# Two-adapter groups: the mixing product from stacked high and low parts, and one branch per block

## The chip, the core and the metric

The kernel runs on one core of one Trainium2 chip. The metric is the device time of one execution in microseconds (us). Before the change three runs gave 1155.87, 1155.98 and 1156.59 us, median 1155.98.

Engines: PE (TensorE, the matrix engine), DVE (VectorE), ACT (ScalarE), POOL (GpSimd), and SP, which here only issues DMAs. Memory on the chip is SBUF (128 partitions) and PSUM (eight banks, the targets of matrix products).

## The reference, cut to what matters

128 sequences of 32 tokens with 512 features pass through two layers. Both choose weights per sequence by an index; the second one, where the change lies, is:

```
gate = x1 @ W_gate.T + (x1 @ A_gate[id].T) @ B_gate[id].T * 0.5      # F = 1376 channels, rank 16
up   = x1 @ W_up.T   + (x1 @ A_up[id].T)   @ B_up[id].T   * 0.5
act  = silu(gate) * up
down = act @ W_down.T + (act @ A_down[id].T) @ B_down[id].T * 0.5
gates = softmax(down @ Wr.T)                                         # 4 experts
mix  = sum_e 2 * gates[e] * ((down @ A[e].T) @ Bm[e].T)              # rank 8 each
out  = x1 + (down @ W.T + b) + mix
```

`id` is `itok_B_2_6`, drawn from 2 to 6, so five of the sixteen adapters occur.

## The kernel before, in words

A first phase (about the first 230 us) folds weights and computes the first layer. Among other things it folds `W_down` with the 548 columns of router, expert A and `W` (`w2`), and the down adapters' B parts with the same 548 columns (`b2_dram`). The second phase is a loop over NG = 16 groups of GB = 8 sequences, sorted by adapter, so GT = 256 tokens per group in two tiles of 128. A group whose eight sequences use at most two adapters is a *pair group* (`is_pair`), and PE, ACT and DVE take a shorter path for it by branches (on PE the helper `by_kind`, L727 to L732).

Within a group the 1376 channels are FB = 11 blocks `f`. For each block PE computes `base(g, f)` (24 products of 256 columns: high times high, high times low and low times high parts of float32 in the format F32R, for gate and up and four chunks of features), `lora_b(g, f)` (two products in a pair group, six otherwise), and `down(g, f - 2)` (12 products of up to 306 columns into four banks that collect the whole group). ACT applies silu and splits off the high part of the result, DVE multiplies and forms the low part. Each engine has its own instruction list in program order; they are tied by semaphores.

When a group g - 1 is complete, its remainder, the *post* steps, is woven into the blocks of group g (`PE_POST`, `ACT_POST`, `DVE_POST`, L65, give the block at which a step stands):

- at f = 0, DVE `keep_sums` (L1492) masks the down adapters' sums into `comb`, and takes the rest of the sums into `xo`;
- PE post 0 (f = 2) transposes `comb` into a bank, ACT post 0 copies it to `td_t`, PE post 1 (f = 3) multiplies it by the first 36 columns of `b2`;
- DVE post 2 and 4 with ACT post 3 compute the softmax and write the gated expert part into `comb`;
- PE post 4 (f = 5, L838 to L841) transposes `comb` again, ACT post 4 (f = 5, L1080) copies it to `comb_t`;
- PE post 5 (f = 6, L842 to L846), the *mixing product*, multiplies the 97 rows of `comb_t` (64 for adapters, 32 for experts, a row of ones for the bias) by the 512 other columns of `b2`, in plain float32, once for each tile;
- DVE post 6 (f = 7) adds the result to `xo`, and SP stores it.

Fifteen of the mixing products so stand inside the loop, at f = 6 of groups 1 to 15. That of the last group stands behind the loop, where all seven steps follow one another.

SP loads, for every group, the adapter rows of `b2` (`load_b2`, L429) once the mixing product before has been done (`mix_done`), in one list with all the other loads and stores.

Of the kernel before, what the change touches and what calls it, by code (L numbers as in the profile page):

```python
# [32 lines left out]
P = 128  # L33
# [23 lines left out]
CW = DR + E1 * R1 + 1  # L57
# [7 lines left out]
PE_POST, ACT_POST, DVE_POST = {2: 0, 3: 1, 5: 4, 6: 5}, {2: 0, 4: 3, 5: 4}, {4: 2, 5: 4, 7: 6}  # L65
# [13 lines left out]
K_END = K_HI + 1  # L79


def constants():
# [19 lines left out]
    c[:, K_HI] = i // TAIL != 1  # L102
    return c
# [29 lines left out]
def adaln_ffn_program(nc, d, out):  # L133
    ctx = ExitStack()
    with ctx:
# [3 lines left out]
        def dram(name, shape):  # L139
# [32 lines left out]
        b_sign = Z.place("b_sign", [P, NG], F32)  # L172
        x0 = Z.at
# [76 lines left out]
        td_t = Y.place("td_t", [DR, GT], F32)  # L250
# [23 lines left out]
        ad = X.place("ad", [P, GB, FB, R], F32)  # L274
        agu_hi = X.place("agu_hi", [P, KC * 2, GB, R], F32R)
        agu_lo = X.place("agu_lo", [P, KC * 2, GB, R], F32R)

# [47 lines left out]
            sem(n) for n in ("comb_transposed", "comb_t_ready", "mix_done", "out_ready"))  # L325
        out_stored = [sem(f"out_stored{k}") for k in range(2)]
# [24 lines left out]
        def tails(tables, agu):  # L351

            rows = agu[:, :, :].rearrange("p b (c q r) -> p q c b r", c=KC, q=2)
            return [(t[:, :, FW[0]:P].rearrange("p c (s r) -> p c s r", s=2), rows[:, q, :, 4:6, :]) for q, t in enumerate(tables)]

# [21 lines left out]
        def _(sp):  # L377
# [50 lines left out]
            def load_b2(g, loras):  # L428
                wait(sp, mix_done, 2 * g)  # L429
                for j in range(GB):  # L430
                    rows = (j % SPT) * R
                    sp.dma_start(b2[rows:rows + R, j // SPT, :], b2_dram[bass.ds(loras[j] * R, R), :]).then_inc(b2_loaded, 16)
# [141 lines left out]
            for u in range(2):  # L574
                sp.dma_start(b2[DR:CW, u, LP:W2C], d["bm"]).then_inc(b2_loaded, 16)
# [20 lines left out]
        def _(pe):  # L596
# [175 lines left out]
            def lora_b(g, f):  # L772
# [8 lines left out]
                def add(pair):  # L781
                    terms = ((b_x[k], t_x),) if pair else ((b_hi[k], t_hi), (b_hi[k], t_x), (b_x[k], t_hi))
                    rows = 3 * TAIL if pair else P
                    for q in range(2):
                        for n, (b, t) in enumerate(terms):
                            last = pe.matmul(dst[0:FW[f], q * GT:(q + 1) * GT], b[0:rows, q, 0:FW[f]], t[0:rows, q, :], start=False,  # L786
                                             stop=(q == 1 and n == len(terms) - 1), skip_group_check=True)
                    last.then_inc(gu_done, 1)

                by_kind(g, add)  # L790

            def down(g, f, first, tiles=(0, 1)):
# [12 lines left out]
                def tables(pair):  # L805
                    for u in tiles:
                        a_hi, a_lo = (x[f % 3][0:w, u * P:(u + 1) * P] for x in (act_hi, act_lo))
                        for lhs, table in ((a_hi, w2_hi), (a_hi, w2_lo), (a_lo, w2_hi)):
                            for h in range(2):

                                a, b = 0, HALF
                                if pair and u == h:
                                    a, b = (DR // 2, HALF) if u == 0 else (0, HALF - DR // 2)
                                c0 = u * DR + h * HALF
                                last = pe.matmul(bank[2 * u + h][:, a:b], lhs, table[0:w, f, c0 + a:c0 + b],  # L815
                                                 start=(f == 0 and table is w2_hi and lhs is a_hi),
                                                 stop=(f == FB - 1 and lhs is a_lo))
# [811 lines left out]
```

## Time and profile before

| | |
|---|---|
| median of three runs | 1155.98 us |
| profiled execution, its own time | 1156.09 us |
| its span, first to last instruction | 1154.2 us |
| PE busy | 1108.9 us, 96% of the span |
| PE loading weights (beside PE) | 1048.6 us, 91% |
| DVE busy | 519.8 us, 45% |
| ACT busy | 437.0 us, 38% |
| share of the chain that ended last on PE | 88% |
| of that: base L752, down L815, mixing L845 | 43%, 25%, 3% |

How to read it: products on PE overlap, so the length of one row is not what it costs; the distance between the starts of consecutive rows is. In a timeline row the first number is the start in us from the start of the span, the second the length, `xN` how many equal instructions are merged into the row, and the bracket at the end the idle time before it and who ended it. A float32 product appears as two matmul instructions.

### The profile page before, as it was taken

How to read it: one execution, taken by the hardware profiler on the slowest of the kernel's cores; microseconds unless marked ns; L12 is line 12 of the kernel's file. 1: busy time of each engine (PE TensorE's matmuls, PEld its weight loads, DVE VectorE, ACT ScalarE, POOL GpSimd, SP SyncE). 2: the span in 40 equal slices, each digit the busy share in tenths (PEclk: the TensorE clock that was granted, in tenths of full speed). 3: DMA queues.
4: the chain of work that ended last, by engine and by line, in shares of the span. 5: the costliest groups of instructions: out<-in, count | busy, mean ns of one | idle time of the engine just before them, and what ended most of it. 6: DMA issues, size and time to landing. Idle time of an engine off the chain costs nothing.

```text
span 1154.2 us, 26378 instructions
## 1 busy us (share of the span) xinstructions
PE 1108.9 (96%) x7996; PEld 1048.6 (91%) x7997; DVE 519.8 (45%) x1505; ACT 437.0 (38%) x1230; POOL 4.6 (0%) x12
## 2 busy tenths in 40 slices
PE   6999899678999999999999999999999999999997
PEld 6788668478999999999999999999999999999996
DVE  5465554534535343434353444343435353444442
ACT  4333322334434334334343434242434343334432
POOL 0000000000000000000000000000000000000000
PEclk9999999888999999999999999999999999999998
DMA  7431786343332222223232323222222223232311
GB/s 287 169 134 51 227 258 195 124 111 104 77 86 75 69 74 74 72 69 79 67 87 61 84 56 87 62 80 64 78 71 71 71 72 78 71 74 71 79 27 28
DMA packets 118601, 108.94 MB, mean 94 GB/s; under 512 B 53648, under 2 KB 89744, under 8 KB 117562
## 3 DMA queue, kind: packets, MB, share of 16 engines
q1 hardware_dynamic: 110378, 88.61, 27.8%
q10 hardware_dynamic: 6928, 12.76, 2.9%
q0 software_dynamic: 1152, 5.64, 1.7%
q8 instruction: 94, 1.54, 0.6%
q14 instruction: 49, 0.40, 0.1%
HBM read 86.04 MB, written 20.88 MB: 93 GB/s over the span
## 4 chain that ended last, share of the span: by engine, by line
PE 88%; SPq 4%; DMA 4%; issue 2%; DVE 1%; ACT 1%; DVEq 0%; ACTq 0%
PE bank L752 43%; PE bank L815 25%; PE bank L599 4%; PE bank L786 4%; PE bank L601 4%; PE bank L600 4%; DMA x_sorted<-x1o 3%; PE bank L845 3%; DMA bdn<-in_b_down 1%; PE bank L722 1%; SPq L399 1%; PE bank L834 1%; SPq L389 1%; SPq L407 1%; SPq L426 1%
## 5 line engine op out<-in xcount | busy, mean ns | idle before, releaser
L1530 DVE TENSOR_TENSOR sg<-sg,bank 128x256 f32<-128x256 f32 (+1 forms) x176 | 73.7, 419 | 322.4 <-ACT sg L1100 322.4
L752 PE MATMUL bank<-xt_hi,wg_hi 128*128 128x256 f32 x704 | 199.9, 284 | 2.8 <-DVE wu_lo L1142 1.9
L1100 ACT ACTIVATE sg<-bank 128x256 f32<-128x256 f32 (+1 forms) x176 | 67.5, 384 | 352.4 <-PE bank L786 352.4
L752 PE MATMUL bank<-xt_hi,wu_lo 128*128 128x256 f32 x704 | 199.8, 284 | 0.0
L752 PE MATMUL bank<-xt_hi,wu_hi 128*128 128x256 f32 x704 | 199.8, 284 | 0.0
L752 PE MATMUL bank<-xt_lo,wu_hi 128*128 128x256 f32 x704 | 199.7, 284 | 0.0
L752 PE MATMUL bank<-xt_lo,wg_hi 128*128 128x256 f32 x704 | 199.7, 284 | 0.0
L752 PE MATMUL bank<-xt_hi,wg_lo 128*128 128x256 f32 x704 | 199.6, 284 | 0.0
L815 PE MATMUL bank<-w_hi,act_hi 128*128 128x274 f32 (+1 forms) x704 | 165.7, 317 | 0.2 <-ACT act_hi L885 0.2
L815 PE MATMUL bank<-w_hi,act_lo 128*128 128x274 f32 (+1 forms) x704 | 152.2, 297 | 0.0
L815 PE MATMUL bank<-w_lo,act_hi 128*128 128x274 f32 (+1 forms) x704 | 152.0, 298 | 0.0
L752 PEld LDWEIGHTS bank<-xt_hi,wg_hi 128*128 128x128 f32 x704 | 135.1, 192 | 3.4 <-issue 2.3
L752 PEld LDWEIGHTS bank<-xt_hi,wu_lo 128*128 128x128 f32 x704 | 135.5, 192 | 0.0
L752 PEld LDWEIGHTS bank<-xt_hi,wu_hi 128*128 128x128 f32 x704 | 135.5, 192 | 0.0
L752 PEld LDWEIGHTS bank<-xt_lo,wu_hi 128*128 128x128 f32 x704 | 135.5, 192 | 0.0
L752 PEld LDWEIGHTS bank<-xt_hi,wg_lo 128*128 128x128 f32 x704 | 134.9, 192 | 0.0
L752 PEld LDWEIGHTS bank<-xt_lo,wg_hi 128*128 128x128 f32 x704 | 134.8, 192 | 0.0
L815 PEld LDWEIGHTS bank<-w_hi,act_hi 128*128 128x128 f32 (+1 forms) x704 | 113.4, 190 | 11.1 <-issue 9.5
L815 PEld LDWEIGHTS bank<-w_lo,act_hi 128*128 128x128 f32 (+1 forms) x704 | 114.7, 190 | 0.0
L815 PEld LDWEIGHTS bank<-w_hi,act_lo 128*128 128x128 f32 (+1 forms) x704 | 114.6, 190 | 0.0
L885 ACT ACTIVATE act_hi<-sg 128x256 fp32r<-128x256 f32 (+1 forms) x176 | 73.5, 418 | 66.9 <-DVE sg L1530 66.9
L1443 DVE SCALAR_TENSOR_TENSOR b_x<-b_hi,b_sign,bst 128x256 fp32r<-128x256 f32 (+1 forms) x176 | 83.7, 476 | 22.9 <-ACT b_hi L885 21.2
(204 smaller groups left out, 1540.5 us busy)
## 6 DMA issues: line engine op xcount, KB each, us to landing
bst<-in_b_gu SPq DMA_DIRECT2D x128, 92.0 KB, 2.9
bst<-in_b_gu SPq DMA_DIRECT2D x128, 80.0 KB, 2.7
xs<-in_x SPq DMA_DIRECT2D x136, 64.0 KB, 2.3
x_sorted<-x1o ACTq DMA_DIRECT2D x34, 256.0 KB, 2.4
agu<-in_a_gu SPq DMA_DIRECT2D x128, 64.0 KB, 1.8
xo<-x_sorted SPq DMA_DIRECT2D x128, 64.0 KB, 1.8
out<-xo SPq DMA_DIRECT2D x124, 64.0 KB, 1.6
ad<-in_a_down SPq DMA_DIRECT2D x128, 48.0 KB, 1.8
```

The costliest lines, as they stand in the source:

```text
L389: sp.dma_start(agu[:, j, :], d["a_gu"][loras[j]]).then_inc(agu_loaded, 16)
L599: pe.matmul(dst, lhs[0], rhs[0], start=start, stop=False)
L600: pe.matmul(dst, lhs[0], rhs[1], start=False, stop=False)
L601: return pe.matmul(dst, lhs[1], rhs[0], start=False, stop=stop)
L752: return pe.matmul(dst[:, q * GT:(q + 1) * GT], w[k][:, c, cols], (xt_hi, xt_lo)[m][:, c, :], start=(at == 0), stop=False, skip_group_chec ...
L786: last = pe.matmul(dst[0:FW[f], q * GT:(q + 1) * GT], b[0:rows, q, 0:FW[f]], t[0:rows, q, :], start=False, stop=(q == 1 and n == len(terms ...
L815: last = pe.matmul(bank[2 * u + h][:, a:b], lhs, table[0:w, f, c0 + a:c0 + b], start=(f == 0 and table is w2_hi and lhs is a_hi), stop=(f ...
L845: pe.matmul(m_bank[u][:, :], comb_t[:, u * P:(u + 1) * P], b2[:, u, LP:W2C], start=True, stop=True)\
L885: return act.activation(dst, src, ACT.Copy)
L1100: act.activation(sg[k][0:FW[f], :], gu_bank[k][0:FW[f], 0:GT], ACT.Silu).then_inc(silu_done, 1)
L1443: dve.scalar_tensor_tensor(b_x[k][:, :, 0:FW[f]], b_hi[k][:, :, 0:FW[f]].bitcast(F32), b_sign[:, bass.ds(g, 1)], bst[h][:, :, c0:c0 + FW[f ...
L1530: dve.tensor_tensor(s, s, gu_bank[k][0:FW[f], GT:2 * GT], ALU.mult).then_inc(mul_done, 1)
```

## The change

In a pair group the adapter part of `b2` has, for both tiles, the same two adapters. So the rows are arranged anew: rows 0 to 31 two adapters, 32 to 63 the experts, 64 the ones, 65 a second bias row, 66 to 97 the two places that only groups of more adapters use. (`comb_at`, `C_G`, `C_ONE`, `C_I`, and CW is 98 for 97.) The mixing product of a pair group is then done in F32R. `mw[0]` holds the high parts of the 64 rows of `b2` (with bias) and under them their low parts, `mc[0]` the high part of `comb` twice, `mw[1]` high parts again and `mc[1]` the low part of `comb`: two F32R products of 512 columns for each tile in place of one float32 product. New for that:

- ACT post 1 (f = 3) copies 66 x 512 elements of `b2` to `mw[0]`; DVE post 1 (f = 4, behind post 2) makes `mw[1]` and the low rows of `mw[0]` by two operations of 512 columns; for the last group both stand at f = 9 of that group itself;
- ACT post 4 (f = 5) reads `is_pair`, branches, and copies two times 64 x 256 in place of once 97 x 256; DVE post 5 (f = 6) makes `mc[1]`;
- PE post 5 waits for these and branches on the kind of the group;
- `keep_sums` writes `comb` by four operations of 32 columns for two of 64; a few constants are set at the end of group 0, SP loads the bias row two more times before group 0's `b2`.

Apart from that, `lora_b`, the post steps and `down` of one block, which each held a branch of their own, go into one branch (`rest`), with both kinds of the group written out in it.

```diff
-PE_POST, ACT_POST, DVE_POST = {2: 0, 3: 1, 5: 4, 6: 5}, {2: 0, 4: 3, 5: 4}, {4: 2, 5: 4, 7: 6}
+PE_POST, ACT_POST, DVE_POST = {2: 0, 3: 1, 5: 4, 6: 5}, {2: 0, 3: 1, 4: 3, 5: 4}, {4: (2, 1), 5: (4,), 6: (5,), 7: (6,)}
...
# PE
                 elif at == 5:
                     pe.wait_ge(comb_t_ready, h + 1)
-                    for u in range(2):
-                        pe.matmul(m_bank[u][:, :], comb_t[:, u * P:(u + 1) * P], b2[:, u, LP:W2C], start=True, stop=True)\
-                            .then_inc(mix_done, 1)
+                    pe.wait_ge(mc_lo_ready, h + 1)
+                    pe.wait_ge(mw_ready, h + 1)
+
+                    def mix(pair):
+                        for u in range(2):
+                            cols = slice(u * P, (u + 1) * P)
+                            if pair:
+                                pe.matmul(m_bank[u][:, :], mc[0][:, cols], mw[0][:, :], start=True, stop=False)
+                                last = pe.matmul(m_bank[u][:, :], mc[1][:, cols], mw[1][0:C_ONE + 2, :], start=False, stop=True)
+                            else:
+                                last = pe.matmul(m_bank[u][:, :], comb_t[:, cols], b2[:, u, LP:W2C], start=True, stop=True)
+                            last.then_inc(mix_done, 1)
+
+                    by_kind(h, mix)
...
-                    lora_b(g, f)
-                    if not first and f in PE_POST:
-                        post(g - 1, PE_POST[f])
-                    if f == FB - 1 and not last:
-                        transpose_x1(g + 1, (g + 1) % 2, (g + 1) // 2)
-                    down(g, f - 2, first)
-                down(g, FB - 2, first, [0])
+                    def rest(pair):
+                        lora_b(g, f, pair)
+                        if not first and f in PE_POST:
+                            post(g - 1, PE_POST[f])
+                        if f == FB - 1 and not last:
+                            transpose_x1(g + 1, (g + 1) % 2, (g + 1) // 2)
+                        down(g, f - 2, first, pair)
+                        if f == FB - 1:
+                            down(g, FB - 2, first, pair, [0])
+                    by_kind(g, rest)
...
# ACT
+                elif at == 1:
+                    act.wait_ge(b2_loaded, 16 * GB * (h + 1) + 64)
+                    wait(act, mix_done, 2 * h)
+                    if not isinstance(h, int) or h < NG - 1:
+                        act.wait_ge(lora_a_done, h + 2)
+                    copy(mw[0][0:C_ONE + 2, :], b2[0:C_ONE + 2, 0, LP:W2C]).then_inc(mw_hi_ready, 1)
...
                 elif at == 4:
+                    act.reg_load(act_pair, is_pair[0:1, bass.ds(h, 1)])
+                    with act.If_eq(act_pair, 0):
+                        act.wait_ge(comb_transposed, h + 1)
+                        copy(comb_t[:, :], m_bank[1][0:CW, 0:GT])
                     act.wait_ge(comb_transposed, h + 1)
-                    copy(comb_t[:, :], m_bank[1][0:CW, 0:GT]).then_inc(comb_t_ready, 1)
+                    copy(mc[0][0:C_ONE, :], m_bank[1][0:C_ONE, 0:GT])
+                    copy(mc[0][C_ONE:P, :], m_bank[1][0:C_ONE, 0:GT]).then_inc(comb_t_ready, 1)
...
# DVE
+                if at == 1:
+                    dve.wait_ge(mw_hi_ready, h + 1)
+                    dve.scalar_tensor_tensor(mw[1][0:C_ONE + 2, :], mw[0][0:C_ONE + 2, :].bitcast(F32), bias_sign[0:C_ONE + 2, 0:1],
+                                             b2[0:C_ONE + 2, 0, LP:W2C], ALU.mult, ALU.add).then_inc(mw_bias_ready, 1)
+                    dve.wait_ge(mw_bias_ready, h + 1)
+                    lo(mw[0][C_ONE:P, :], b2[0:C_ONE, 0, LP:W2C], mw[0][0:C_ONE, :]).then_inc(mw_ready, 1)
+                elif at == 5:
+                    dve.wait_ge(comb_t_ready, h + 1)
+                    lo(mc[1][0:C_ONE, :], m_bank[1][0:C_ONE, 0:GT], mc[0][0:C_ONE, :]).then_inc(mc_lo_ready, 1)
```

On PE at block f = 6 of group 1 the list read, from the last product of the part for groups of more adapters in `lora_b` (L786) over the mixing product (L845) to the first ones of `down` (L815):

```order
L786 MATMUL bank<-t_hi,b_x_151 128x256
L731 UNCONDITIONAL_BRANCH
L845 MATMUL bank<-b_127,comb_t 128x512 [waits comb_t_ready]
L845 MATMUL bank<-b_127,comb_t 128x512
L729 COMPARE_AND_BRANCH [waits act_hi_ready,act_lo_ready,ad_lo_ready,ad_hi_ready]
L815 MATMUL bank<-w_hi,act_hi_135 128x274
L815 MATMUL bank<-w_hi,act_hi_135 128x306
```

and now reads, from the branch of the block over `lora_b` of a pair group (L799), the mixing product's own branch and its two kinds (L858 and L859, L861) to `down` (L824):

```order
L744 COMPARE_AND_BRANCH
L799 MATMUL bank<-t_x,b_x_152 128x256 [waits b_x_ready,b_hi_ready]
L799 MATMUL bank<-t_x,b_x_152 128x256
L744 COMPARE_AND_BRANCH [waits mw_ready,mc_lo_ready,comb_t_ready]
L858 MATMUL bank<-mw_162,mc_164 128x512
L859 MATMUL bank<-mw_163,mc_165 128x512
L858 MATMUL bank<-mw_162,mc_164 128x512
L859 MATMUL bank<-mw_163,mc_165 128x512
L744 UNCONDITIONAL_BRANCH
L861 MATMUL bank<-b_128,comb_t 128x512 x2
L746 UNCONDITIONAL_BRANCH
L824 MATMUL bank<-w_hi,act_hi_136 128x274 [waits act_hi_ready,act_lo_ready,ad_lo_ready,ad_hi_ready]
```

The wait for the mixing product's operands has moved from the product to the branch ahead of it and names two more semaphores; the branch ahead of `down` is gone.

On ACT at f = 5 of group 1 the list read, from the table load of the next silu over the silu (`sg`), the high part (`act_hi`) and the copy of the transposed `comb` to the next `b_hi`:

```order
L1100 ACT_TABLE_LOAD [waits act_lo_ready]
L1100 ACTIVATE sg_141<-bank 128x256 [waits gu_done]
L331 REGISTER_ALU
L885 ACTIVATE w_hi<-ad 128x64 [waits down_done]
L885 ACTIVATE w_hi<-ad 128x64
L885 ACTIVATE act_hi_136<-sg_141 128x256 [waits down_done,mul_done]
L885 ACTIVATE comb_t<-bank 97x256 [waits comb_transposed]
L885 ACTIVATE b_hi_148<-bst_157 128x256 [waits gu_done]
```

and now reads, from the second of the two `w_hi` on:

```order
L913 ACTIVATE w_hi<-ad 128x64
L913 ACTIVATE act_hi_137<-sg_142 128x256 [waits down_done,mul_done]
L1117 ISA
L1117 TENSOR_LOAD is_pair
L1118 COMPARE_AND_BRANCH
L913 ACTIVATE comb_t<-bank 98x256 [waits comb_transposed]
L1118 UNCONDITIONAL_BRANCH
L913 ACTIVATE mc_164<-bank 64x256 [waits comb_transposed]
L913 ACTIVATE mc_164<-bank 64x256
L913 ACTIVATE b_hi_149<-bst_158 128x256 [waits gu_done]
```

Between `act_hi` and the next `b_hi` there are now a load of `is_pair` into a register, a branch that a pair group takes past `comb_t`, and two copies into `mc`.

## Rows read from the trace of the kernel before

**Rows 1.** Stretches: length, busy us by engine (x count), granted PE clock, DMA share, GB/s.
```profile
300.00:400.00 100.00, 99.99 (x778) 97.17 (x777) 44.34 (x145) 40.59 (x125) 0.00 (x0) 1.00 0.29 76
...
1146.00:1150.00 4.00, 3.34 (x4) 0.97 (x4) 0.84 (x2) 0.39 (x1) 0.00 (x0) 0.62 0.03 8
```

**Rows 2.** Groups of PE instructions by line and shape: busy us, mean ns.
```profile
L786 PE MATMUL bank<-t_x,b_x 96*128 96x256 f32 x320 | 65.2, 285 | 6.9 <-DVE b_x L1443 6.9
...
L845 PE MATMUL bank<-b,comb_t 97*128 97x512 f32 x64 | 31.6, 617 | 0.5 <-ACT comb_t L885 0.5
```

**Rows 3.** PE timeline at block f = 6 of a group.
```profile
611.48 1.88 PE L845 MATMUL bank<-b,comb_t 97*128 97x512 f32 x4
612.80 0.84 PE L815 MATMUL bank<-w_hi,act_hi 128*128 128x274 f32 x2
613.48 0.43 PE L815 MATMUL bank<-w_lo,act_hi 128*128 128x274 f32 x2
613.75 0.43 PE L815 MATMUL bank<-w_hi,act_lo 128*128 128x274 f32 x2
```

**Rows 4.** PE timeline, first phase: F32R products of 512 columns.
```profile
119.63 0.39 PE L599 MATMUL bank<-c_hi,xh 128*128 x1
...
122.13 0.39 PE L601 MATMUL bank<-c_hi,xl 128*128 x1
```

**Rows 5.** PE timeline across the branch that ends block f = 0.
```profile
581.96 0.28 PE L752 MATMUL bank<-xt_hi,wu_hi 128*128 128x256 f32 x1
582.08 0.28 PE L752 MATMUL bank<-xt_lo,wu_hi 128*128 128x256 f32 x1
582.20 0.28 PE L752 MATMUL bank<-xt_hi,wu_lo 128*128 128x256 f32 x1
582.32 0.44 PE L815 MATMUL bank<-w_hi,act_hi 128*128 128x306 f32 x2
```

**Rows 6.** ACT timeline at blocks f = 4, 5, 6 and 9 of that group.
```profile
602.02 0.39 ACT L1100 ACTIVATE sg<-bank 128x256 f32<-128x256 f32 x1 [3.91 <-PE bank L786]
...
607.61 0.42 ACT L885 ACTIVATE act_hi<-sg 128x256 fp32r<-128x256 f32 x1 [0.20 <-DVE sg L1530]
607.93 0.37 ACT L885 ACTIVATE comb_t<-bank 97x256 f32<-97x256 f32 x1
...
611.68 0.39 ACT L1100 ACTIVATE sg<-bank 128x256 f32<-128x256 f32 x1 [3.08 <-PE bank L786]
...
629.11 0.31 ACT L885 ACTIVATE wg_hi<-agu 128x128 fp32r<-128x128 f32 x1 [0.27 <-issue]
```

**Rows 7.** DVE timeline at blocks f = 4 to 6 of that group.
```profile
602.43 0.42 DVE L1530 TENSOR_TENSOR sg<-sg,bank 128x256 f32<-128x256 f32 x1 [3.22 <-ACT sg L1100]
...
608.06 0.43 DVE L1142 TENSOR_TENSOR act_lo<-sg,act_hi 128x256 fp32r<-128x256 f32 x1 [0.21 <-ACT act_hi L885]
...
612.10 0.42 DVE L1530 TENSOR_TENSOR sg<-sg,bank 128x256 f32<-128x256 f32 x1 [2.98 <-ACT sg L1100]
```

**Rows 8.** Groups of DVE instructions by line and shape.
```profile
L1142 DVE TENSOR_TENSOR t_x<-t_f,t_hi 32x512 fp32r<-32x512 f32 x16 | 11.0, 687 | 11.1 <-ACT t_hi L885 11.1
...
L1509 DVE SCALAR_TENSOR_TENSOR comb<-mask_down,bank 128x64 f32<-128x64 f32 x32 | 5.7, 219 | 4.7 <-issue 2.9 <-DVE mask_down L1496 1.5
```

**Rows 9.** Timeline of the last group: SP's load of its `b2`.
```profile
1124.11 5.01 SPq L432 DMA_DIRECT2D b<-b_dram  x8
```

**Rows 10.** Timeline of the last group: ACT at block f = 9.
```profile
1132.90 0.42 ACT L885 ACTIVATE act_hi<-sg 128x256 fp32r<-128x256 f32 x1 [0.20 <-DVE sg L1530]
```

**Rows 11.** Timeline behind the loop, all engines: the last mixing product and what follows.
```profile
1146.04 0.39 ACT L885 ACTIVATE comb_t<-bank 97x256 f32<-97x256 f32 x1 [1.48 <-PE bank L840]
1146.47 3.34 PE L845 MATMUL bank<-b,comb_t 97*128 97x512 f32 x4 [0.47 <-ACT comb_t L885]
...
1150.70 1.78 ACTq L1127 DMA_DIRECT2D out<-xo  x4
```

**Rows 12.** DMA queues of the page: packets, MB, share of 16 engines.
```profile
q8 instruction: 94, 1.54, 0.6%
```

More of the change, by code:

```diff
@@ L172, in adaln_ffn_program @@
         b_sign = Z.place("b_sign", [P, NG], F32)
+        bias_sign = Z.place("bias_sign", [P, 1], F32)
         x0 = Z.at
@@ L274, in adaln_ffn_program @@
         ad = X.place("ad", [P, GB, FB, R], F32)
+        over_agu = Region(nc, X.at, X.at + 2 * KC * 2 * GB * R * 4)
         agu_hi = X.place("agu_hi", [P, KC * 2, GB, R], F32R)
         agu_lo = X.place("agu_lo", [P, KC * 2, GB, R], F32R)
+        mw = [over_agu.place(f"mw{k}", [P, D], F32R) for k in range(2)]
+        mc = [over_agu.place("mc0", [P, GT], F32R), X.place("mc1", [C_ONE + 2, GT], F32R)]
         bank = [ctx.enter_context(nc.psum_tensor(f"bank{i}", [P, 512], F32)) for i in range(8)]
@@ L770, in base, with lora_b @@
                 by_kind(g, last_and_lora_a)
-            def lora_b(g, f):
+            def lora_b(g, f, pair):
                 dst, k = gu_bank[(g + f) % 2], (g + f) % 2
@@ L779, in lora_b, with down @@
                     pe.wait_ge(t_lo_ready, g + 1)
[L781 to L792, printed above, removed]
+                terms = ((b_x[k], t_x),) if pair else ((b_hi[k], t_hi), (b_hi[k], t_x), (b_x[k], t_hi))
+                rows = 3 * TAIL if pair else P
+                for q in range(2):
+                    for n, (b, t) in enumerate(terms):
+                        last = pe.matmul(dst[0:FW[f], q * GT:(q + 1) * GT], b[0:rows, q, 0:FW[f]], t[0:rows, q, :], start=False,
+                                         stop=(q == 1 and n == len(terms) - 1), skip_group_check=True)
+                last.then_inc(gu_done, 1)
+            def down(g, f, first, pair, tiles=(0, 1)):
                 w = FW[f]
@@ L803, in down @@
                     wait(pe, lp_copied, 2 * g)
[L805 to L817, printed above, removed]
-                    if 1 in tiles:
-                        last.then_inc(down_done, 1)
-                by_kind(g, tables)
+                for u in tiles:
+                    a_hi, a_lo = (x[f % 3][0:w, u * P:(u + 1) * P] for x in (act_hi, act_lo))
+                    for lhs, table in ((a_hi, w2_hi), (a_hi, w2_lo), (a_lo, w2_hi)):
+                        for h in range(2):
+                            a, b = 0, HALF
+                            if pair and u == h:
+                                a, b = (DR // 2, HALF) if u == 0 else (0, HALF - DR // 2)
+                            c0 = u * DR + h * HALF
+                            last = pe.matmul(bank[2 * u + h][:, a:b], lhs, table[0:w, f, c0 + a:c0 + b],
+                                             start=(f == 0 and table is w2_hi and lhs is a_hi),
+                                             stop=(f == FB - 1 and lhs is a_lo))
+                if 1 in tiles:
+                    last.then_inc(down_done, 1)
             def post(h, at):
@@ L852, in _, with first_two @@
             base(0, 1, True)
-            lora_b(0, 0)
-            lora_b(0, 1)
+            def first_two(pair):
+                lora_b(0, 0, pair)
+                lora_b(0, 1, pair)
+            by_kind(0, first_two)
             for g in range(NG):
@@ L1112, in body @@
                         split_agu(g + 1)
+                    if f == 9 and last:
+                        post(g, 1)
                 if not last:
@@ L1118, in _ @@
             keep_lp(NG - 1)
-            for at in range(5):
+            for at in (0, 3, 4):
                 post(NG - 1, at)
@@ L1522, in body @@
                     if not first and f in DVE_POST:
-                        post(g - 1, DVE_POST[f], 1 - par)
+                        for at in DVE_POST[f]:
+                            post(g - 1, at, 1 - par)
                     if f + 1 < FB:
@@ L1542, in body @@
                         split_agu(g + 1)
+                    if f == 9 and last:
+                        post(g, 1, par)
                 if not last:
@@ L1548, in _ @@
             keep_sums(NG - 1, 1)
-            for at in range(7):
+            for at in (2, 4, 5, 6):
                 post(NG - 1, at, 1)
```

57 lines of the change are left out of this document (40 added, 17 removed).

## The prediction

> **What bounds the kernel now.** I read four views, in this order. First the stretches: in a hundred microseconds of the group loop PE is busy for 99.99 of them at a granted clock of 1.00, the higher level of 2.4 GHz, DVE and ACT for 44 and 41 [rows 1]. So the loop costs what PE's list costs, and an edit is worth what it takes from that list, as long as the other two keep up. Second the groups by shape: `lora_b` stands with 320 products in the form that only pair groups use, two for each of 10 blocks in 16 groups [rows 2]. All 16 groups take the pair path, so the new product is used in all of them. Third PE's timeline at f = 6, where the change cuts. Fourth the timelines of ACT and DVE around that place, for the time at which the operands of the new product can be there, and that of the end, where nothing runs beside the mixing product.
>
> **The mixing product in the loop.** The four float32 passes of a group begin at 611.48, and `down` begins at 612.80, 1.32 us later. The first pair of `down` then takes 0.68 us to the next start where the pair after it takes 0.27 [rows 3]: the last pass still runs, and 0.41 us of that belong to it. So a group pays 1.32 + 0.41 = 1.73 us. The four new instructions are F32R products of 512 columns, which the first phase has: from 119.63 to 122.13 there are eleven steps, 2.50 / 11 = 0.227 us each [rows 4], four make 0.91 us. The gain is 0.82 us for a group and, for the fifteen mixing products inside the loop, 15 x 0.82 = 12.3 us. All of it is on PE, so all of it counts. The bounds from the same rows are narrow: at 2.4 GHz 512 columns can't take less than 0.213 us (13.2 us in all), and with an allowance of 0.1 us lost where F32R follows float32 it is 10.8 us.
>
> **Branches.** Of the 24 branches of a group on PE nine fall away, and one for the mixing product is inside that count (`rest` stands once per block for `lora_b` and `down`). What is one worth? At the end of block 0 the trace holds all three cases side by side: 581.96 to 582.08 has no branch between, 582.08 to 582.20 a compare and branch, 582.20 to 582.32 the jump of a pair group over 25 products that it doesn't need [rows 5]. Each step is 0.12 us. PE's list runs ahead of the array, so I cost a branch at nothing. The rows resolve 0.01 us, so at most 145 x 0.01 = 1.5 us could hide in them; below nothing isn't excluded for the longer jumps (rival 2). The Trainium skill (Advanced Engine Details and Errata, section Control Flow Timing) gives a compare and branch about 108 ns and a plain branch about 51 ns. By that rule, were it paid on PE, the 145 pairs less would give back an estimated 23 us and the time would be about 1120 us; by the row just read it is nothing, and I follow the row.
>
> **Do the operands come in time?** PE's new wait names two more semaphores, and behind it the whole PE list queues. Before, `comb_t` was ready at 607.93 + 0.37 = 608.30 and PE wanted it at 611.48: 3.2 us to spare [rows 3, 6]. Now ACT first loads a register and branches; the same pair at f = 9 leaves 0.27 us of issue time [rows 6]. Then come two copies for one, at most 0.37 more, and DVE's low part of 256 columns, 0.43 as `act_lo` [rows 7]. That is 1.07 us later, with 2.1 us left. `mw` is made one to two blocks earlier: ACT's copy of 512 columns (at most the 0.69 us that DVE needs for 512) fits into 3.91 us of idle time ahead of the silu of f = 4 [rows 6, 8], DVE's two operations, 2 x 0.69 [rows 8], into the 3.22 us ahead of its product of f = 4 [rows 7]. What stands behind them on these engines, `b_hi` and `b_x` of the next block, is wanted by PE a block later. At f = 6 DVE's new operation delays `b_x` by about a microsecond, with 2.98 us of idle time behind it [rows 7]. `keep_sums` takes two instructions more, 2 x 0.22 [rows 8], at f = 0, for PE post 0 at f = 2. All that I cost at nothing in the loop. Without that cover, DVE's three big operations and ACT's copies would be 1.4 + 0.4 + 0.7 + 0.6 = 3.1 us for a group.
>
> **Edges, once each.** The constants at the end of group 0 are five small instructions more, by the nearest small DVE operation 5 x 0.22 = 1.1 us [rows 8], and SP's two more loads before group 0's `b2` are 2 x 0.63 = 1.3 us by the eight loads in 5.01 [rows 9]. The first has PE's last `down` of group 0 as cover, the second the blocks up to f = 3 of group 1, where `b2` is first read. I take 0.1 us for both and for the extra copy in the first phase, and 1.3 as the upper end. In the last group ACT waits for `b2` at f = 9, from 1132.90 + 0.42 = 1133.3 on [rows 10]. The last of these loads was issued at 1129.1 [rows 9], and block 9 now comes 0.8 us sooner against it, so 3.4 us are left for landing, and ACT has idle time behind.
>
> **The tail.** Behind the loop nothing hides anything. To its chain come two more operations of `keep_sums` (+0.2, rather less than 2 x 0.22), a second copy (+0.3), DVE's low part with its handover (+0.48) and the branch, which now stands behind a wait (+0.1, up to the 0.27 that ACT showed): about +1.1. Against that the float32 product took 3.34 us, 0.84 for a pass, since the granted clock had fallen to 0.62 in that stretch [rows 1, 11], so to the lower level of 1.2 GHz for the most part; PE had been waiting for the softmax steps before. Four F32R products at that level are 4 x 2 x 0.227 = 1.82 us. Net 1.1 - 1.5 = -0.4 us, and the last stores, issued from 1150.70 [rows 11], move up by as much. If the clock were still at the higher level, 0.91 us: 1.1 - 2.4 = -1.3. If nothing of the pass time were saved, +1.1.
>
> **Sum.** -12.3 (loop) + 0 (branches) + 0.1 (edges) - 0.4 (tail) = -12.6 us. The profiled execution took 1156.09 us, 1.9 more than its span of 1154.2, and 0.11 more than the median of 1155.98. So 1156.09 - 12.6 = 1143.5, and with the 0.11 taken off 1143.4 us.
>
> **Rivals.**
> 1. *The operands come late and PE waits at f = 6.* It would take more than 2.1 us beyond my 1.07. For it: four handovers now stand between PE's transpose and the product, where there were two. Against it: the idle times of 3 us and more in rows 6 and 7. With 3.1 us, the price of all the new work without cover, PE would wait 1.0 us for a group and the time be 1143.4 + 15 = 1158; at 2.9 us nothing is left of the gain (1156), at 2.5 us half of it (1149).
> 2. *The longer jumps cost code fetches; slower.* The part that a pair group jumps over grows: at f = 10 it is now 6 of `lora_b`, 8 transposes and 18 of `down`, 32 products, against 25 before at the most. Code arrives in 94 packets that take 0.6% of 16 engines' span [rows 12], 0.006 x 16 x 1154.2 / 94 = 1.2 us each. If each block of each group stalled once for a packet, PE would lose 9 x 1.2 = 10.6 us for a group; with one such stall in each group, at f = 10, it is 16 x 1.2 = 18.9 us, and 1143.4 + 18.9 = 1162 us. From 0.8 us for a group on it is slower than before. Against it: the jump over 25 products in rows 5 is free. The Trainium skill (Runtime: NRT & Kernel Launch, section Instruction fetch mechanics) states that prefetch is sequential and that a taken branch out of the pages held must fetch its target first, which is how such a stall would arise; rows 5 don't show it.
> 3. *The branches did cost PE time*, more than the rows let see: by 0.01 us for each of the 145, 1141.9 us; by all of the rule above, 1120.
> 4. *The new products run no faster* (a pass of 512 columns as long as a float32 pass, 0.43): then PE's list is as long as before, 15 x 0.82 us are lost, and the tail costs 1.1 us more than before: 1156 + 1.1 + 0.1, about 1157. Against it stand rows 4. That the pair path isn't taken, so that the change does nothing, is excluded by rows 2.
>
> **Chances.** The forecast, gain in the loop whole or nearly so, 0.88; rival 1 in a form that leaves a smaller gain 0.03, with all of it lost 0.02; rival 2 0.04; rival 3 beyond the range 0.01; rival 4 0.02. The likeliest case by itself spans 1141.5 (branches a little, tail at the higher level) to 1146 (0.1 us lost at each format change, the edges uncovered). I widen this to 1140.5 and 1147.5 for part of rivals 1 and 3. A change under 0.2%, 2.3 us, is about what a measurement of this kernel can't tell from none. Faster by more: 0.88 + 0.03 + 0.01 = 0.92; same 0.03 (rival 4 and half of rival 1's loss); slower 0.05 (rival 2 and the other half).
>
> **What would show it.** Right: the four instructions at L858 and L859 take 0.9 us to the next start of full pitch in the loop; the span of a group falls by 0.8; PE is busy for the whole stretch still, with no idle time at f = 6; steps across branches stay at 0.12. Wrong: PE rows at L858 that waited for DVE `mc` or for issue; a longer silu wait on ACT at f = 4 to 6; a gap behind the jump at f = 10; in the tail a mixing product that begins more than 1.4 us later than by the old chain.

## The result, and the profile after

Five runs of the kernel after gave 1135.29 to 1141.04 us, median 1135.95; the kernel before on the same chip 1155.87. By the medians that is 19.9 us faster, where 12.6 were forecast, and below the range that was given. The ratio over the runs is 0.9841, 95% interval 0.9822 to 0.9859, or 16 to 21 us. The profiled execution is the one of 1141.04 us. The first lines of its page:

```profile
span 1139.1 us, 26314 instructions
## 1 busy us (share of the span) xinstructions
PE 1089.6 (96%) x7996; PEld 1048.2 (92%) x7997; DVE 552.1 (48%) x1591; ACT 454.0 (40%) x1262; POOL 4.6 (0%) x12
```

PE's busy time is 19.3 us less, its share still 96%; DVE and ACT have 32 and 17 us more. Stretches of the kernel after, in the columns of [rows 1]:

```profile
500.00:600.00 100.00, 100.00 (x802) 99.64 (x801) 48.49 (x152) 40.37 (x129) 0.00 (x0) 1.00 0.29 74
1130.00:1134.00 4.00, 1.83 (x5) 1.33 (x6) 1.14 (x6) 0.75 (x2) 0.00 (x0) 0.68 0.00 0
```

In the loop PE is still never idle at the higher level of its clock, so the gain is in the length of PE's list. Beside it the weight loads (second number) now fill 99.64 of 100 us, before 97.17 [rows 1] (97.61 in this same stretch): in the loop, places have gone at which PE could not load ahead. Most of that is the mixing product: with it back in float32 (experiment 9) the loads fill 98.02 us of this stretch.

Since PE is the bound, the time is read in one number: the distance from one mixing product to the next, a mean over the 14 distances in the loop. It was 56.07 us and is 54.74. Split by the starts of PE's rows, in us for a group:

| place on PE | before | after | difference |
|---|---|---|---|
| mixing product, and the first pair of `down` behind it | 1.32 + 0.67 | 0.93 + 0.27 | -0.79 |
| `lora_b` ahead of post 1, its product, pair behind | 0.33 + 0.56 + 0.38 | 0.24 + 0.36 + 0.35 | -0.32 |
| `lora_b` ahead of post 0, its transposes, pair behind | 0.27 + 0.30 + 0.37 | 0.27 + 0.14 + 0.35 | -0.17 |
| all the rest of a group | | | -0.05 |
| group | 56.07 | 54.74 | -1.33 |

Fifteen groups make -20.0 us. The profiled executions themselves differ by 1156.09 - 1141.04 = 15.05 us: the 14 distances give 784.94 - 766.31 = 18.6, what lies behind the last of them 1.0, and 4.5 were lost ahead of the first mixing product in the loop, which stood at 331.02 and now at 335.53 us. That first phase also varied from run to run in the experiments below, from 328.6 to 334.3 us, whatever they changed. So groups are compared by this distance, and times only with their spread in mind.

**The mixing product.** PE's timeline of the kernel after at f = 6, to be laid beside [rows 3]:

```profile
609.18 0.40 PE L858 MATMUL bank<-mw,mc 128*128 128x512 f32 x1
609.42 0.40 PE L859 MATMUL bank<-mw,mc 66*128 66x512 f32 x1
609.65 0.40 PE L858 MATMUL bank<-mw,mc 128*128 128x512 f32 x1
609.89 0.39 PE L859 MATMUL bank<-mw,mc 66*128 66x512 f32 x1
610.12 0.43 PE L824 MATMUL bank<-w_hi,act_hi 128*128 128x274 f32 x2
610.38 0.43 PE L824 MATMUL bank<-w_lo,act_hi 128*128 128x274 f32 x2
```

Four steps of 0.23 us, 0.94 in all, and the first pair of `down` at its usual pitch.

**Post 1.** This place stood in no term of the forecast. First the kernel before at f = 3, PE and its weight loads (PEld):

```profile
596.08 0.40 PE L786 MATMUL bank<-t_x,b_x 96*128 96x256 f32 x2
596.41 0.63 PE L834 MATMUL bank<-b,td_t 64*128 64x36 f32 x4
596.97 0.54 PE L815 MATMUL bank<-w_hi,act_hi 128*128 128x274 f32 x2
...
596.40 0.52 PEld L834 LDWEIGHTS bank<-b,td_t 64*128 64x128 f32 x4
596.97 0.30 PEld L815 LDWEIGHTS bank<-w_hi,act_hi 128*128 128x128 f32 x2
```

and the kernel after:

```profile
594.09 0.40 PE L799 MATMUL bank<-t_x,b_x 96*128 96x256 f32 x2
594.33 0.53 PE L841 MATMUL bank<-b,td_t 98*128 98x36 f32 x4
594.70 0.52 PE L824 MATMUL bank<-w_hi,act_hi 128*128 128x274 f32 x2
...
594.21 0.53 PEld L841 LDWEIGHTS bank<-b,td_t 98*128 98x128 f32 x4
594.67 0.30 PEld L824 LDWEIGHTS bank<-w_hi,act_hi 128*128 128x128 f32 x2
```

The small float32 product of post 1 now runs over all 98 rows of `td_t` where it ran over 64, because `comb` was arranged anew. It got shorter by that: its first weights are loaded at 594.21, while `lora_b` still runs, and the product starts 0.12 us later; before, load and product began together, 0.32 us behind the start of `lora_b`. The same shows at its other end. Before, the first load of `down` began together with its product at 596.97, 0.20 us behind the start of the last float32 pass; now it begins at 594.67, under that pass, and the product starts 0.11 us behind the start of the pass.

**Post 0.** The kernel before, PE at f = 2 of two groups, each behind DVE's `b_x` on which that `lora_b` waits:

```profile
421.75 0.48 DVE L1443 SCALAR_TENSOR_TENSOR b_x<-b_hi,b_sign,bst 128x256 fp32r<-128x256 f32 x1
...
422.56 0.44 PE L786 MATMUL bank<-t_x,b_x 96*128 96x256 f32 x2
422.89 0.46 PE L828 MATMUL bank<-ident,comb 128*97 128x128 f32 x2
423.36 0.52 PE L815 MATMUL bank<-w_hi,act_hi 96*128 96x274 f32 x2
...
590.02 0.48 DVE L1443 SCALAR_TENSOR_TENSOR b_x<-b_hi,b_sign,bst 128x256 fp32r<-128x256 f32 x1
...
591.11 0.40 PE L786 MATMUL bank<-t_x,b_x 96*128 96x256 f32 x2
591.35 0.38 PE L828 MATMUL bank<-ident,comb 128*97 128x128 f32 x2
591.50 0.52 PE L815 MATMUL bank<-w_hi,act_hi 96*128 96x274 f32 x2
```

From the transposes (L828) to `down` it is 0.47 us in the one group and 0.15 in the other. In the first, `b_x` was done at 422.23 and PE wanted it at 422.56; call these 0.33 us the lead. In the second the lead was 591.11 - 590.50 = 0.61. Over the 14 groups: six with a lead of 0.28 to 0.34 us have a gap of 0.39 to 0.47, eight with 0.50 to 0.66 have 0.15 to 0.30. After the change the gap is 0.13 to 0.14 in all of them, though the lead is shorter (0.14 or 0.36), since `keep_sums`, which DVE does ahead of `b_x`, has two more operations for `comb` (0.40 us for four, where two took 0.27).

### The profile page after: what moved, and what is told of

The parts are those of the page before. It is cut to its first block, busy times and chain, and to the rows that moved or that the text cites. A ratio compares the mean times of both kernels' runs of the same rounds, so it can differ in the third digit from the quotient of the medians.

```text
span 1139.1 us, 26314 instructions
## 1 busy us (share of the span) xinstructions
PE 1089.6 (96%) x7996; PEld 1048.2 (92%) x7997; DVE 552.1 (48%) x1591; ACT 454.0 (40%) x1262; POOL 4.6 (0%) x12
## 3 DMA queue, kind: packets, MB, share of 16 engines
q8 instruction: 99, 1.62, 0.6%
## 4 chain that ended last, share of the span: by engine, by line
PE 89%; SPq 4%; DMA 3%; issue 2%; DVE 1%; ACT 1%; DVEq 0%; ACTq 0%
PE bank L767 43%; PE bank L824 25%; PE bank L614 4%; PE bank L616 4%; PE bank L615 4%; PE bank L799 4%; DMA bdn<-in_b_down 1%; DMA x_sorted<-x1o 1%; PE bank L737 1%; SPq L413 1%; PE bank L858 1%; PE bank L859 1%; SPq L403 1%; SPq L421 1%; SPq L440 1%
## 5 line engine op out<-in xcount | busy, mean ns | idle before, releaser
L824 PE MATMUL bank<-w_hi,act_hi 128*128 128x274 f32 (+1 forms) x704 | 158.1, 306 | 0.0
L824 PE MATMUL bank<-w_hi,act_lo 128*128 128x274 f32 (+1 forms) x704 | 152.3, 298 | 0.0
L824 PE MATMUL bank<-w_lo,act_hi 128*128 128x274 f32 (+1 forms) x704 | 151.8, 297 | 0.0
L824 PEld LDWEIGHTS bank<-w_hi,act_hi 128*128 128x128 f32 (+1 forms) x704 | 113.8, 191 | 1.3
L824 PEld LDWEIGHTS bank<-w_lo,act_hi 128*128 128x128 f32 (+1 forms) x704 | 114.7, 190 | 0.0
L824 PEld LDWEIGHTS bank<-w_hi,act_lo 128*128 128x128 f32 (+1 forms) x704 | 114.4, 190 | 0.0
```

## The experiments

Ten kernels ran. Where their texts on record name theories by letters: R says that post 1 is shorter because its product has more rows, B that the one branch did that; P that the gap at post 0 went with the separate branches, N that it did not and operands came sooner; L that a branch is paid on PE only where its list has a short lead, F that it is paid for fetching the jump's target.

**1. More rows for post 1, in the kernel before.** The copy to `td_t` takes all 97 rows and the product too; the rows added to `b2` are zeroed once.

```diff
-                        last = pe.matmul(m_bank[1][:, GT + 64 * u:GT + 64 * u + LP], td_t[:, u * P:(u + 1) * P], b2[0:DR, u, 0:LP],
+                        last = pe.matmul(m_bank[1][:, GT + 64 * u:GT + 64 * u + LP], td_t[:, u * P:(u + 1) * P], b2[:, u, 0:LP],
```

> The kernel before with one thing of the change: the small product of post step 1 (36 columns, float32) runs over 97 rows of td_t and b2 in place of 64, the added rows of b2 being zeros; everything else as before. In the trace of the changed kernel that step costs 0.43 us for a group beyond its neighbours, before it 0.76. Theory R (the number of rows decides: a product over 64 rows loads its weights without overlap): the step falls by 0.33 us for a group, the distance between the mixing products of successive groups from 56.07 to about 55.74, 15 x 0.33 = 4.9 us in all, time about 1151. Rival B (the step was dear since it stood between two branches): distance 56.07, time 1156, and the step stays at 0.76.

Measured: 1151.09 us, ratio 0.9958 [0.9942, 0.9975]; group 55.75, 0.32 less than before. Post 1 takes 0.24 + 0.36 + 0.35 as in the kernel after, the gap at post 0 stays (0.31). R holds: half as many rows again on this product make the kernel 4.7 us faster, without any branch touched.

**2. Only 64 rows for post 1, in the kernel after.**

```diff
-                        last = pe.matmul(m_bank[1][:, GT + 64 * u:GT + 64 * u + LP], td_t[:, u * P:(u + 1) * P], b2[:, u, 0:LP],
+                        last = pe.matmul(m_bank[1][:, GT + 64 * u:GT + 64 * u + LP], td_t[0:DR, u * P:(u + 1) * P], b2[0:DR, u, 0:LP],
```

> The changed kernel with the small product of post step 1 over the first 64 rows only (the others are zero or unused in groups of two adapters, which all 16 are). Theory R: the step goes back from 0.43 to 0.76 us, the group from 54.74 to about 55.06, time 4.9 us above the changed kernel's, 1141. Rival B: no change, 54.74 and 1136.

Measured: 1143.49 us, ratio 0.9896 [0.9879, 0.9912]; group 55.06, 0.32 more than after. The same size from the other side. (15 x 0.32 = 4.8 of the 7.5 us; the first phase of its profiled run was as short as others', and 2.7 us of the median stay unexplained.)

**3. 66 and 32 rows, in the kernel after.** The same line with `0:66` and with `0:32`. In pair groups the rows left out, here and in experiment 2, add nothing to this product: behind the 32 adapter rows come experts and ones, whose columns of `b2` are zero here, and the unused places.

> The changed kernel with the small product of post step 1 over 66 rows in place of 98 (the rest is unused in groups of two adapters). If more than 64 rows is what counts, the step stays at 0.43 us and the group at 54.74; if the time falls with the number of rows in proportion, the step is at about 0.65 us and the group at 54.95.

> The changed kernel with the small product of post step 1 over 32 rows (those of the two adapters, all that counts in these groups). If a product over a part of the rows costs as the one over 64 did, the step is at 0.76 us and the group at 55.06; if it is the fewer rows the dearer, above that.

Measured, one run each: 1138.12 us and group 54.73 with 66 rows, 1143.61 and 55.04 with 32. So 66 rows are as good as 98, and 32 as bad as 64. The weight loads of this product as groups by shape, with 66, 32 and (experiment 2) 64 rows, in three fences:

```profile
L841 PEld LDWEIGHTS bank<-b,td_t 66*128 66x128 f32 x64 | 8.5, 191 | 0.7 <-ACT td_t L913 0.7
```

```profile
L841 PEld LDWEIGHTS bank<-b,td_t 32*128 32x128 f32 x64 | 8.3, 185 | 2.7 <-ACT td_t L913 0.7
```

```profile
L841 PEld LDWEIGHTS bank<-b,td_t 64*128 64x128 f32 x64 | 8.3, 186 | 2.7 <-ACT td_t L913 0.7
```

One load takes about the same time in all three; what differs is the idle time ahead of the loads, 0.7 us in all or 2.7: with 64 rows or fewer the first load of a group doesn't begin under the product before.

**4. One branch for three, in the kernel before.** Only the second part of the change: `rest` as in the diff of the change, float32 mixing and 64 rows kept.

```diff
-                    lora_b(g, f)
-                    if not first and f in PE_POST:
-                        post(g - 1, PE_POST[f])
...
-                    down(g, f - 2, first)
+                    def rest(pair):
+                        lora_b(g, f, pair)
+                        if not first and f in PE_POST:
+                            post(g - 1, PE_POST[f])
...
+                        down(g, f - 2, first, pair)
...
+                    by_kind(g, rest)
```

> The kernel before with one branch per block on PE for lora_b, post steps and down, and nothing else of the change (the mixing product float32, the small product over 64 rows). Theory P (right after a change of group PE's list has no lead, so each branch there costs time): the gap behind post step 0 at f = 2, which varied from 0.15 to 0.47 us, is 0.14 in every group, and 0.2 us fall away for a group, distance 55.86, time about 1153. Rival N (branches cost nothing, the gap came from operands that the change delivers sooner): distance 56.07, time 1156, gap as before. Rival B of the runs before: post step 1 falls by 0.33 here, distance 55.5, time 1148.

Measured: 1151.25 us, ratio 0.9957 [0.9941, 0.9974]; group 55.78, 0.28 less. PE at f = 2 of a group, with DVE's `b_x`:

```profile
422.84 0.48 DVE L1445 SCALAR_TENSOR_TENSOR b_x<-b_hi,b_sign,bst 128x256 fp32r<-128x256 f32 x1
...
423.56 0.40 PE L784 MATMUL bank<-t_x,b_x 96*128 96x256 f32 x2
423.80 0.38 PE L820 MATMUL bank<-ident,comb 128*97 128x128 f32 x2
423.94 0.52 PE L809 MATMUL bank<-w_hi,act_hi 96*128 96x274 f32 x2
```

The lead is as short as in any group here (423.56 - 423.32 = 0.24), and still the gap is 0.14, as in all 14 groups. The reason stands in the trace's records of the waits and branches on PE's list, which the timeline leaves out. Here the block's compare-and-branch stands ahead of the wait for `b_x`; behind that wait there is no branch until `down` is issued, and the last of the three waits that `down` brings is reached 0.38 to 0.47 us after the end of `b_x`. In the kernel before, counted from the end of `b_x` too, the list has a compare-and-branch at 0.15 to 0.18, the jump over the other kind from 0.30 to 0.33 on (0.17 to 0.30 long), the three waits (the last at 0.77 to 0.89) and a second compare-and-branch at 0.87 to 1.00. The first load of `down` follows that one by 0.12 us in all 14 groups, so it is the list that `down` waits for there.

Post 1 has its 0.56 us still. P holds, B and N fall.

**5. Separate branches, in the kernel after.** The reverse of 4.

> The changed kernel with the branches of lora_b and down apart again, as before the change; mixing product and small product as changed. Theory P: the gap behind post step 0 comes back, the group takes 54.94 in place of 54.74, time about 1139. Rival N: 54.74 and 1136. Rival B: post step 1 goes back to 0.76 and the group to 55.3, time 1144.

Measured: 1141.79 us, ratio 0.9883 [0.9853, 0.9914]; group 55.09, 0.35 more than after, and more than 4 had given. PE at f = 2 and `b_x`:

```profile
421.04 0.48 DVE L1487 SCALAR_TENSOR_TENSOR b_x<-b_hi,b_sign,bst 128x256 fp32r<-128x256 f32 x1
...
421.79 0.50 PE L801 MATMUL bank<-t_x,b_x 96*128 96x256 f32 x2
422.13 0.38 PE L843 MATMUL bank<-ident,comb 128*98 128x128 f32 x2
422.51 0.53 PE L830 MATMUL bank<-w_hi,act_hi 96*128 96x274 f32 x2
```

The gap is 0.29 to 0.48, mean 0.38, with leads of 0.28 to 0.47 (mean 0.36, in the kernel before 0.46), with the four operations of `keep_sums` ahead of `b_x`. P holds in kind; its 54.94 for a group was too low. Call what the steps from `lora_b` to post 0 and from there to `down` take beyond 0.24 and 0.14 the loss: lead and loss together are 0.62 to 0.77 us in every group here and 0.62 to 0.75 in the kernel before. That fits a list that needs 1.00 us or a little more from the end of `b_x` to `down`: 1.00 - 0.24 - 0.14 = 0.62.

**6. Another lead, in the kernel before, branches untouched.** DVE makes `b_x` of block 2 between the `comb` operations and the additions of `keep_sums`, so earlier.

```diff
-            def keep_sums(g, par):
+            def keep_sums(g, par, between=lambda: None):
...
                     last.then_inc(td_ready, 1)
+                between()
...
-                    if f + 1 < FB:
+                    if f + 1 < FB and (first or f != 1):
                         split_b(g, par, f + 1)
...
-                        keep_sums(g - 1, 1 - par)
+                        keep_sums(g - 1, 1 - par, lambda: split_b(g, par, 2))
```

> The kernel before with DVE's order changed at one place: the low part b_x of block f = 2 is made ahead of the four additions of keep_sums, not behind them. No branch and no product is changed. In the trace of before it was ready at 590.50, and PE's lora_b of block 2 began at 591.11, so PE's list had 0.6 us of lead when it came to the two branches around post step 0. Theory L (branches cost time only where that lead is short): b_x is ready about 1.2 us sooner, the gap behind post step 0 is 0.14 us in every group with the branches still there, and the group takes 55.8 to 55.9 us, time about 1152.5. Rival F (these branches cost time by themselves, since their target has to be fetched or because two stand close together): gap and 56.07 us as before, 1156.

Measured: 1152.99 us, ratio 0.9975 [0.9961, 0.9989]; group 55.86, 0.20 less than before, by moving one DVE instruction. PE at f = 2 and `b_x`:

```profile
419.58 0.48 DVE L1443 SCALAR_TENSOR_TENSOR b_x<-b_hi,b_sign,bst 128x256 fp32r<-128x256 f32 x1
...
421.71 0.40 PE L786 MATMUL bank<-t_x,b_x 96*128 96x256 f32 x2
421.95 0.38 PE L828 MATMUL bank<-ident,comb 128*97 128x128 f32 x2
422.09 0.52 PE L815 MATMUL bank<-w_hi,act_hi 96*128 96x274 f32 x2
```

With a lead of 1.65 us here (1.55 to 1.81 in the 14 groups) the same branches leave the gap at 0.14. They stand on PE's list as before, the jump with its 0.17 to 0.30 us, but the first load of `down` now follows the second compare-and-branch by 0.33 to 0.58 us: the list is ahead. L holds. F, by which they would cost the same however early `b_x` is, falls. Experiment 4 had gained 0.08 more; 0.07 of it stand at the `lora_b` of block 1, whose `b_x` was not moved here (1.69 us from the first product of `down` to it, with one branch for three 1.62).

**7. Both: separate branches and early `b_x`, in the kernel after.** The edit of 6 in the kernel of 5.

> The kernel after, with the branches apart again as before the change, and with b_x of block 2 made by DVE between the comb operations and the additions of keep_sums, so that PE's list reaches the three branches of post 0 with a lead of 1.5 us and more instead of 0.3 to 0.5. By the theory that a branch costs only where the lead is short: post 0 to down 0.14 us in all groups, lora_b to post 0 0.24, a group 54.70 to 54.75 us, the time within 2 us of the kernel after (about 1136). By the rival that one branch for three is worth something by itself: post 0 to down 0.3 to 0.4 as with the branches apart (0.38), a group 55.09, the time about 1141.8.

Measured: 1134.39 us, ratio 0.9816 [0.9784, 0.9848]; group 54.71, the gap 0.13 to 0.15. Without the one branch for three, and as fast as the kernel after. What 5 had lost (5.8 us) comes back by one instruction that moves on another engine.

**8. Early `b_x`, in the kernel after.** The edit of 6 alone. In the kernel after six of the 14 groups have a lead of only 0.14 to 0.15 us, and take 0.31 to 0.32 from `lora_b` to post 0 where the others take 0.24:

```profile
424.91 0.47 PE L799 MATMUL bank<-t_x,b_x 96*128 96x256 f32 x2
425.22 0.38 PE L835 MATMUL bank<-ident,comb 128*98 128x128 f32 x2
425.36 0.52 PE L824 MATMUL bank<-w_hi,act_hi 96*128 96x274 f32 x2
```

> The kernel after, with b_x of block 2 made between the comb operations and the additions of keep_sums. In the kernel after, six of fourteen groups reach post 0 with a lead of 0.14 to 0.15 us and take 0.31 from lora_b to post 0 where the others take 0.24. By the theory of the lead: 0.24 in all groups, a group 54.70 us for 54.74, 0.5 us in all, which the times can't tell from no change (1135 to 1136). By a rival that these 0.07 us are lora_b's own: 0.31 stays in every other group.

Measured: 1135.87 us, ratio 0.9820 [0.9792, 0.9848]; group 54.67, 0.24 (at most 0.25) in all groups. As the theory of the lead had it, and too small to show in the times. Neither 7 nor 8 can be told from the kernel after.

**9. Float32 mixing, in the kernel after.** PE and ACT take the path of groups with more adapters for the mixing product alone; ACT's and DVE's work for `mc` and `mw` stays and is unused.

```diff
-                            if pair:
+                            if False:
...
-                    with act.If_eq(act_pair, 0):
-                        act.wait_ge(comb_transposed, h + 1)
-                        copy(comb_t[:, :], m_bank[1][0:CW, 0:GT])
+                    act.wait_ge(comb_transposed, h + 1)
+                    copy(comb_t[:, :], m_bank[1][0:CW, 0:GT])
```

> The changed kernel with the mixing product as before, in float32 from comb_t and b2; ACT makes comb_t besides the new parts, which are computed but not used. What the F32R form is worth by itself: by rows 1.71 - 0.93 = 0.78 us for a group, so a group of 55.51 in place of 54.74 and about 15 x 0.78 = 11.7 us, and in the tail 0.9 us more besides: 1148.5. If the products interact with the other two parts (less gap behind post step 0 because the mixing product is shorter) it is less, 0.65 us for a group, 1146.

Measured: 1149.99 us, ratio 0.9946 [0.9929, 0.9963]; group 55.53, 0.79 more than after:

```profile
611.90 1.88 PE L861 MATMUL bank<-b,comb_t 98*128 98x512 f32 x4
613.22 0.84 PE L824 MATMUL bank<-w_hi,act_hi 128*128 128x274 f32 x2
613.89 0.43 PE L824 MATMUL bank<-w_lo,act_hi 128*128 128x274 f32 x2
```

The steps are those of [rows 3], 1.32 and 0.67. The product has 98 rows here and had 97 before, both more than 64, so the number of rows plays no part in it. Of the 14.0 us in the times 15 x 0.79 = 11.9 lie in the loop; the rest lies behind it, where the float32 products and ACT's copy of `comb_t`, which here comes on top, have no cover.

**The sum.** Undone one by one in the kernel after, the three parts cost 0.79 + 0.32 + 0.35 = 1.46 us for a group; together they gave 1.33. The excess is at the branches: they are dearer behind the longer `keep_sums` (0.35, experiment 5) than in the kernel before (0.28, experiment 4). From there the branch and row parts give 0.28 + 0.32, which leaves 0.73 for mixing with all the work that it brings.

## Why the prediction was wrong

**The step that failed first: a product that was not listed.** The forecast counted the edits at post 5, at `keep_sums` and at the branches. The product of post 1 has another extent in the change too (`b2[:, u, 0:LP]` for `b2[0:DR, u, 0:LP]`), and had no line in the sum. Experiments 1 and 2: 0.32 us for a group, 15 x 0.32 = 4.8 us, the larger part of the 7.3 us that the forecast is off. The trace of before showed the loss, in the rows shown above: four passes over 36 columns took 0.56 us at L834, and the step from `lora_b` to them 0.33 where it is 0.24 from `lora_b` to the transposes at 591.11.

**The step that failed second: "I cost a branch at nothing".** It rested on [rows 5], one place behind 23 products in a row, and was taken for the 24 branches of a group. There it is right, and in experiments 6 and 7 it is right at post 0 too. But it depends on the lead, which the prediction itself named ("PE's list runs ahead of the array") and did not ask for elsewhere. At f = 2 `lora_b` waits for a `b_x` that DVE makes behind `keep_sums`; there PE's list has 0.28 to 0.66 us, three branches lie close together (ahead of `lora_b`, where the wait is, behind it, and ahead of `down`), and 0.17 us at post 0 and some of the 0.05 of the rest (at the other `lora_b`) were paid, 2.6 to 3.3 us for 15 groups; experiment 4 alone measured 4.2. Rival 3, that branches did cost PE time, so held in kind, though not as 0.01 us on each of 145 branches: one place bears most of it. The rule of the Trainium skill (Advanced Engine Details and Errata, section Control Flow Timing) would have given back an estimated 23 us. The trace has 2.6 to 4.2 us in its place, since elsewhere PE's list is ahead. Of the two prices that the Trainium skill states there it agrees with the 108 ns of a compare-and-branch (0.12 us from the second one at post 0 to the load behind it), not with the 51 ns of a plain branch: the jump over the other kind takes 0.17 to 0.30 us on PE's list there.

**Mixing product: right.** 1.73 us were read for the old one and 0.91 forecast for the new one; measured 1.32 + 0.40 = 1.72 (the pair behind at 0.67 for 0.27) and 0.93, for the F32R pitch is 0.233 us here and 0.227 in [rows 4]. 15 x 0.79 = 11.9 us for 12.3. Rival 4 falls.

**Operands in time: right.** The kernel after, ACT and DVE at f = 5 and 6:

```profile
605.86 0.77 ACT L913 ACTIVATE mc<-bank 64x256 fp32r<-64x256 f32 x2
...
606.66 0.42 DVE L1185 TENSOR_TENSOR mc<-bank,mc 64x256 fp32r<-64x256 f32 x1 [0.48 <-ACT mc L913]
```

The low part is ready at 606.66 + 0.42 = 607.08, PE wants it at 609.18: 2.1 us to spare, the number forecast. Rival 1 falls. What DVE's added work did cost was not there, but in the lead at f = 2, where the prediction counted 2 x 0.22 for `keep_sums` (measured 0.13 in all) and said that PE has till f = 2; true for the transposes, not for the `b_x` behind them.

**Longer jumps: right.** Instruction traffic is 99 packets for 94, 0.6% still, PE busy for the whole stretch, and the step from the last product of `down` over the jump to the first product of the next block is 0.126 to 0.147 us throughout the loop, before 0.126 to 0.142. Rival 2 falls.

**Tail: right in sign.** The kernel after behind the loop:

```profile
1130.69 0.43 PE L847 MATMUL bank<-ident,comb 128*98 128x128 f32 x2 [1.89 <-DVE comb L1536]
1131.15 0.76 ACT L913 ACTIVATE mc<-bank 64x256 fp32r<-64x256 f32 x2 [1.45 <-PE bank L847]
1131.95 0.42 DVE L1185 TENSOR_TENSOR mc<-bank,mc 64x256 fp32r<-64x256 f32 x1 [1.31 <-ACT mc L913]
1132.60 0.79 PE L858 MATMUL bank<-mw,mc 128*128 128x512 f32 x1 [1.48 <-ACT mc L913]
1133.18 0.63 PE L859 MATMUL bank<-mw,mc 66*128 66x512 f32 x1
1133.61 0.63 PE L858 MATMUL bank<-mw,mc 128*128 128x512 f32 x1
1134.03 0.63 PE L859 MATMUL bank<-mw,mc 66*128 66x512 f32 x1
```

From the second transposes to the mixing product it is 1.91 us, 0.98 more than the 0.93 of before, and `keep_sums` adds 0.09: 1.07 for the +1.1 that was forecast. The four products take 0.58, 0.43, 0.42 and 0.63 to the end, 2.06 for the 3.34 of before, at a granted clock of 0.68 in that stretch: 1.3 saved, where 1.5 were forecast. From the first `comb` operation of `keep_sums` to the end it is 12.40 us for 12.60: -0.2 for -0.4.

**The whole.** -11.9 (mixing) - 4.8 (post 1) - 2.6 (post 0) - 0.7 (rest) - 0.2 (tail) = -20.2 us, beside -19.9 measured. Forecast were -12.3, nothing, 0 (as branches), nothing and -0.4, with 0.1 for the edges. Open stays why the time ahead of the first mixing product varies between executions by some 7 us; the waits in it were not followed up, and the profiled run of after shows it at its longest. Under that spread the 0.1 us of the edges can't be seen, and that the sum meets the medians to 0.3 us is in part luck.

## What to carry to other kernels

List every instruction whose operand extent a change alters, also where only a shared constant or a slice does it, and look at what PE's loads do around it: a product may get faster by more rows. Before a branch is called free, look for the wait ahead of it: the free one stood behind a long stretch of products that could be queued, the paid one a third of a microsecond behind the event that let PE go on. And where a list is short of lead, an earlier producer on another engine gives most of what taking the branches out does: 0.20 of 0.28 us for a group in experiments 6 and 4.

## What the runs showed of the hardware

- A float32 product whose stationary part has 64 rows or 32 doesn't begin its first weight load under the F32R product before it, and the F32R product behind it doesn't begin its own under the last float32 pass; with 66, 97 or 98 rows both do. For four passes over 36 columns this is 1.27 us, neighbours included, for 0.95. The Trainium skill (TensorE: Matmul & The Clock Gate, section LDWEIGHTS (loading the stationary operand)) has a load of 32 rows take as long as one of 128; the runs agree for the load itself, 185 and 191 ns. The difference is in when it can begin. What in the array causes it was not tried.
- Branches on PE: 0.14 us from the transposes to `down` with leads from 1.4 us up, 0.15 to 0.30 at 0.50 to 0.66 us, 0.29 to 0.48 at 0.28 to 0.47 us, all with the same branches; with one compare-and-branch that stands ahead of the wait, 0.14 at 0.24 us.
- On PE's list at that place a jump took 0.17 to 0.32 us, and three waits in a row that were already met stood 0.11 us apart.
- 512 columns in F32R took 0.233 us from start to start with new weights for each product, at a granted clock of 1.00.
